# Expert biases: from a matmul per slot to rows gathered and added by VectorE

### Which function is being tuned?

```python
def _L1_ffn_ref(x, Wr, br, W1, b1, W2, b2):
    ...
    for e in range(E):
        h = jax.nn.relu(t @ W1[e] + b1[e])
        y = h @ W2[e] + b2[e]
        out = out + combine[:, e:e + 1] * y
    return out.reshape(orig_shape)

def _L2_ffn_ref(x, Wg, Wgu, bgu, Wd, bd):
    ...
    gu = jnp.einsum('nd,edh->enh', xf, Wgu) + bgu[:, None, :]
    g, u = jnp.split(gu, 2, axis=-1)
    h = jax.nn.silu(g) * u
    eo = jnp.einsum('enh,ehd->end', h, Wd) + bd[:, None, :]
    out = jnp.einsum('end,ne->nd', eo, comb)
    return out.reshape(b, t, d)
```

### Which lines change?

The bias matmuls, their tables and the preparation of those in the first layer go. Per slot, GpSimd gathers the slot's bias row onto all 128 partitions, once for the up bias (4 KB per partition) and once for the down bias (1 KB). VectorE adds the up bias while it moves PSUM to SBUF, and the down bias in the place of the copy of y; ScalarE applies its function from SBUF. The up bias has two buffers in L1_ffn and four in L2_ffn, the down bias two. In L1_ffn ScalarE's conversion of a weight chunk now stands ahead of the function of the chunk before it. Some semaphores are shared by the stages.

```diff
@@ moe_tensor: up
                     for kb in range(KD):
-                        product(pe, psum[:, c, :], pairs(xt_hi, xt_lo)(slice(None), parity, kb, slice(None)),
-                                pairs(up_hi_of[x][parity], up_lo_of[x][parity])(slice(None), kb, cols), kb == 0, False)
-                    pe.matmul(psum[:, c, :], one(sel_rows[:, e, :]), bias_rows24[:, cols], start=False, stop=True).then_inc(
-                        s.h_ready, 1)
+                        ins = product(pe, psum[:, c, :], pairs(xt_hi, xt_lo)(slice(None), parity, kb, slice(None)),
+                                      pairs(up_hi_of[x][parity], up_lo_of[x][parity])(slice(None), kb, cols), kb == 0, kb == KD - 1)
+                    ins.then_inc(s.h_ready, 1)
@@ down_
-                pe.matmul(o, one(sel_rows[:, e, :]), bias_rows24[:, 1024:1024 + D], start=False, stop=True).then_inc(s.y_ready, 1)
+                ins.then_inc(s.y_ready, 1)
@@ moe_scalar: active, step
-                a.wait_ge(s.h_ready, begun["h_ready"] + k * 2 + c + 1)
+                a.wait_ge(s.h_biased, begun["h_biased"] + k * 2 + c + 1)
                 if x == "L1_ffn":
-                    a.activation(slot_h[:, c * BANK:(c + 1) * BANK], psum[:, c, :], ACT.Relu).then_inc(s.h_kept, 1)
+                    cols = slice(c * BANK, (c + 1) * BANK)
+                    a.activation(slot_h[:, cols], slot_h[:, cols], ACT.Relu).then_inc(s.h_kept, 1)
                 else:
-                    a.activation(slot_silu[:], psum[:, 0, :], ACT.Silu).then_inc(s.silu_kept, 1)
+                    a.activation(slot_silu[:], slot_h[:, BANK:2 * BANK], ACT.Silu).then_inc(s.silu_kept, 1)
...
                 else:
+                    if not last:
+                        up_hi(k + 1, 0, 1 - parity)
                     active(k, 0)
                     if not last:
-                        up_hi(k + 1, 0, 1 - parity)
+                        up_hi(k + 1, 1, 1 - parity)
                     active(k, 1)
-                    if not last:
-                        up_hi(k + 1, 1, 1 - parity)
                     split_down(k, first)
@@ moe_vector
+            def biased(k, c, at, loads):
+
+                if c == 0:
+                    v.wait_ge(s.up_bias_loaded[at], begun["up_bias"][at] + (loads + 1) * 16)
+                v.wait_ge(s.h_ready, begun["h_ready"] + k * 2 + c + 1)
+                to = c if x == "L1_ffn" else 1 - c
+                v.tensor_tensor(slot_h[:, to * BANK:(to + 1) * BANK], psum[:, c, :],
+                                bias_ring[at][:, c * BANK:(c + 1) * BANK], ALU.add).then_inc(s.h_biased, 1)
...
-                v.wait_ge(s.h_ready, begun["h_ready"] + k * 2 + 2)
-                v.tensor_tensor(slot_h[:, 0:BANK], psum[:, 1, :], slot_silu[:], ALU.mult).then_inc(s.h_kept, 1)
+                v.wait_ge(s.h_biased, begun["h_biased"] + k * 2 + 2)
+                v.tensor_tensor(slot_h[:, 0:BANK], slot_h[:, 0:BANK], slot_silu[:], ALU.mult).then_inc(s.h_kept, 1)
...
-                v.tensor_copy(slot_y[:, parity, :], psum[:, 5, 0:D]).then_inc(s.y_kept, 1)
+                v.wait_ge(s.down_bias_loaded[parity], begun["by_parity"][parity] + (half + 1) * 16)
+                v.tensor_tensor(slot_y[:, parity, :], psum[:, 5, 0:D], bias_down[parity][:], ALU.add).then_inc(s.y_kept, 1)
...
                 if not last:
                     keep_x(k + 1, 1 - parity)
+                biased(k, 0, at, loads)
+                if x == "L1_ffn":
+                    biased(k, 1, at, loads)
+                if not last:
                     up_lo(k + 1, 0, 1 - parity)
                 if x == "L2_ffn":
+                    biased(k, 1, at, loads)
                     gated(k)
                 if not last:
                     up_lo(k + 1, 1, 1 - parity)
@@ moe_pool
+            ring = UP_BIASES[x]
+
+            def load_up_bias(k):
+
+                p.indirect_dma_start(bias_ring[k % ring], None, d[MOE[x][1]],
+                                     bass.IndirectOffsetOnAxis(slot_expert[:, k:k + 1].bitcast(U32), 0)).then_inc(
+                    s.up_bias_loaded[k % ring], 16)
+
+            def load_down_bias(k, parity):
+
+                p.indirect_dma_start(bias_down[parity][:], None, d[MOE[x][3]],
+                                     bass.IndirectOffsetOnAxis(slot_expert[:, k:k + 1].bitcast(U32), 0)).then_inc(
+                    s.down_bias_loaded[parity], 16)
...
+            for k in range(2):
+                load_up_bias(k)
+                load_down_bias(k, k)
             for k in range(SLOTS):
                 if k == 0:
                     p.wait_ge(s.x_turned, begun["x_turned"] + 1)
                     load(2, 0)
+                    for early in range(2, ring):
+                        load_up_bias(early)
                 if k + 3 < SLOTS:
                     p.wait_ge(s.x_turned, begun["x_turned"] + k + 2)
                     load(k + 3, (k + 3) % 2)
+                if k + ring < SLOTS:
+                    p.wait_ge(s.h_biased, begun["h_biased"] + 2 * k + 2)
+                    load_up_bias(k + ring)
                 p.wait_ge(s.y_kept, begun["y_kept"] + k + 1)
                 store(k, k % 2)
+                if k + 2 < SLOTS:
+                    load_down_bias(k + 2, k % 2)
```

More of the change, by code:

```diff
@@ L115, in build @@
         first, second = choice[:, 0], choice[:, 1]
-        expert_pick = keep("expert_pick", [P, E])
         gate = keep("gate", [P, TILES, 2])
@@ L234, in build @@
         made = Area(z.at)
-        split_f = made("split_f", [80, 2, 3, P])
-        split_b = made("split_b", [80, 2, 3, P], BF16)
         before = made("before", [P, P])
@@ L241, in build @@
         expert_w = m("expert_w", [P, E * 4096])
-        sel_rows = m("sel_rows", [P, E, P], BF16)
-        bias_rows24 = m("bias_rows24", [P, 1024 + D], BF16)
+        bias_up = m("bias_up", [P, 2, 1024])
+        bias_down1 = m("bias_down1", [P, D])
         router_raw = m("router_raw", [P, KD, E])
@@ L262, in build @@
         down_hi = m2("down_hi", [P, 4, D], F32R)
+        bias_up_more = Area(m2.at - 4 * 4 * D)("bias_up_more", [P, 2, 1024])
         down_lo = m2("down_lo", [P, 4, D], F32R)
@@ L272, in build @@
         ht_rest = m6("ht_rest", [P, BANK])
+        bias_down = [m6("bias_down0", [P, D]), bias_down1]
         assert max(m5.at, m6.at) <= shared_at
@@ L341, in build @@
         mask_dram = nc.dram_tensor("mask_dram", [NP, N], BF16).ap()
-        bias_scratch = nc.dram_tensor("bias_scratch", [2, 3, E * 10, P], BF16).ap()
         stage_done = sem("stage_done")
@@ L450, in build @@
             r_loaded = sem("moe_r_loaded")
-            b_spread = sem("moe_b_spread")
+            x_loaded = [sem(f"moe_x_loaded{i}") for i in range(2)]
+            y_stored = [sem(f"moe_y_stored{i}") for i in range(2)]
+            up_bias_loaded = [sem(f"moe_up_bias_loaded{i}") for i in range(4)]
+            down_bias_loaded = [sem(f"moe_down_bias_loaded{i}") for i in range(2)]
             item_ready = sem("moe_item_ready")
@@ L465, in build @@
             down_loaded = sem("moe_down_loaded")
-            sel_ready = sem("moe_sel_ready")
+            h_biased = sem("moe_h_biased")
             w_hi = sem("moe_w_hi")
@@ L483, in build @@
         for x in moe_layers:
[L484 to L487, removed]
+            ml[x] = ms
         if moe_layers:
             y_loaded = [sem(f"y_loaded{i}") for i in range(NG)]
-            b_loaded = sem("b_loaded")
-            b_split = sem("b_split")
-            b_placed = sem("b_placed")
         class zs:
@@ L1255, in first_vector @@
                     v.tensor_tensor(zw_lo[:], zw_raw[:], zw_hi[:].bitcast(F32), ALU.subtract).then_inc(s.w_step, 1)
-            if moe_layers:
-                split_biases(v)
             v.wait_ge(ns.w_split, 1)
@@ L1403, in build @@
         TURNS = list(range(0, TILES, 2))
+        UP_BIASES = {"L1_ffn": 2, "L2_ffn": 4}
         H_CHUNKS_OF = {"L1_ffn": 2, "L2_ffn": 1}
         SPLIT_DOWN = {"L1_ffn": True, "L2_ffn": False}
-        moe_counts = dict(w_loaded=16 * E, down_loaded=16 * E, b_spread=16 * 6, sel_ready=2, item_ready=len(TURNS) + 1, item_hi=len(TURNS),
+        moe_counts = dict(w_loaded=16 * E, down_loaded=16 * E, h_biased=2 * SLOTS, item_ready=len(TURNS) + 1, item_hi=len(TURNS),
                           logits=1, gap=1, gap_exp=1, chosen=1, counted=1, placed=1, rows_stored=16, hot_ready=2, mapped=1,
@@ L1412, in build @@
             mb[x] = {name: i * n_ for name, n_ in moe_counts.items()}
-            mb[x].update(r_loaded=32 * i)
+            mb[x].update(r_loaded=32 * i, by_parity=[16 * i * ((SLOTS + 1) // 2), 16 * i * (SLOTS // 2)])
+            mb[x]["up_bias"] = mb[x]["by_parity"] + [0, 0]
         def load_router(q, x):
@@ L1420, in load_router @@
                     s.r_loaded, 16)
[L1422 to L1443, removed]
         def load_up(q, x, e):
@@ L1454, in build @@
                     "L2_ffn": min(E, (k_at - shared_at) // (4 * UP)) if "L2_gnn" in stages else 0}
```

(55 more changed lines are left out.)

### What did one profiled run look like?

One profiled execution on the slowest core, in us unless ns is written; L12 is line 12 of the kernel. 1 busy time (PEld: TensorE's weight loads), 2 busy tenths in 40 slices (PEclk: granted clock), 3 DMA queues, 4 the chain that ended last, 5 costly groups with the idle time before them and its releaser, 6 DMA issues.

```text
span 1301.7 us, 20236 instructions
## 1 busy us (share of the span) xinstructions
PE 1101.3 (85%) x6536; PEld 952.8 (73%) x6568; DVE 792.3 (61%) x1746; ACT 557.3 (43%) x911; POOL 336.0 (26%) x286
## 2 busy tenths in 40 slices
PE   6669997399999964897599998499989995888998
PEld 4548997288888853897377776389978994778886
DVE  8876565666666638674666664744554676554443
ACT  1134333276777633772355563343333343443110
POOL 2141331122332212540133332013302233061011
PEclk9869998599999985897699999699999997889999
DMA  8503833611111122605211111422114212041010
GB/s 292 185 3 117 306 105 104 224 33 32 32 38 34 32 78 88 255 22 184 74 49 44 44 46 54 154 68 78 43 65 160 83 35 101 1 122 32 25 33 29
DMA packets 58330, 114.14 MB, mean 88 GB/s; under 512 B 8919, under 2 KB 40069, under 8 KB 57493
## 3 DMA queue, kind: packets, MB, share of 16 engines
q1 hardware_dynamic: 47764, 90.58, 20.3%
q0 software_dynamic: 7648, 19.77, 4.8%
q10 hardware_dynamic: 2848, 2.88, 0.6%
HBM read 91.26 MB, written 21.95 MB: 87 GB/s over the span
## 4 chain that ended last, share of the span: by engine, by line
PE 61%; issue 16%; DVE 9%; DMA 5%; POOL 4%; ACT 2%; SPq 1%; POOLq 0%; another core or an unknown queue 0%; DVEq 0%; ACTq 0%
PE psum L571 14%; PE psum L573 13%; PE psum L572 13%; PE psum L1577 7%; PE psum L750 3%; PE psum L1560 3%; POOL probs L1068 3%; PE psum L1175 2%; DMA x_rows<-normed 2%; PE psum L1553 1%; DVE normed L595 1%; PE psum L1540 1%; POOL sorted_rows L2410 1%; DVE stats L578 1%; PE psum L622 1%
## 5 line engine op out<-in xcount | busy, mean ns | idle before, releaser
L1797 DVE TENSOR_TENSOR w_up_lo<-expert_w,w_up_hi 128x1024 fp32r<-128x1024 f32 x116 | 142.0, 1225 | 82.0 <-ACT w_up_hi L1627 78.2
L968 DVE TENSOR_TENSOR pt_lo<-psum,pt_hi 128x512 fp32r<-128x512 f32 x132 | 81.1, 641 | 138.3 <-ACT pt_hi L861 138.3
L1068 POOL TENSOR_TENSOR probs<-probs,adj_rows 128x1354 f32<-128x1354 f32 x33 | 96.0, 2908 | 250.7 <-ACT probs L831 250.7
L571 PE MATMUL psum<-values_hi,pt_hi 128*128 128x256 f32 x484 | 142.7, 295 | 12.7 <-DVE pt_lo L968 12.6
L861 ACT CAST pt_hi<-psum 128x512 fp32r<-128x512 f32 x132 | 68.7, 551 | 183.3 <-PE psum L750 175.4
L1627 ACT CAST w_up_hi<-expert_w 128x1024 fp32r x116 | 121.3, 1048 | 42.0 <-DVE target_row L1787 26.7
L573 PE MATMUL psum<-values_hi,pt_lo 128*128 128x256 f32 x484 | 137.8, 285 | 0.0
L572 PE MATMUL psum<-values_lo,pt_hi 128*128 128x256 f32 x484 | 137.4, 284 | 0.0
L1886 POOL DMA_INDIRECT y_rows<-slot_y,target_row x58 | 57.3, 988 | 270.7 <-DVE slot_y L1824 270.7
L1577 PE MATMUL psum<-expert_w,ht_rest 128*128 x464 | 110.4, 381 | 0.8 <-ACT ht_rest L1656 0.8
L571 PE MATMUL psum<-w_up_hi,xt_hi 128*128 128x512 f32 x232 | 108.9, 469 | 1.5 <-issue 1.1
(11 more groups left out here) (409 smaller groups left out, 2834.6 us busy)
## 6 DMA issues: line engine op xcount, KB each, us to landing
adj_rows<-in_adj SPq DMA_DIRECT2D x30, 677.0 KB, 4.6
expert_w<-in_L_ffn_W SPq DMA_DIRECT2D x16, 1024.0 KB, 10.5
expert_w<-in_L_ffn_Wgu SPq DMA_DIRECT2D x8, 1024.0 KB, 8.4
adj_t_rows<-in_adj_t SPq DMA_DIRECT2D x10, 677.0 KB, 8.0
gathered<-y_rows SPq DMA_DIRECT2D x8, 512.0 KB, 5.7
expert_w<-in_L_ffn_Wd SPq DMA_DIRECT2D x8, 512.0 KB, 10.2
routed_raw<-in_f_routed_out SPq DMA_DIRECT2D x4, 1024.0 KB, 9.1
mask_dram<-mask_bias SPq DMA_DIRECT2D x10, 338.5 KB, 6.3
```

The lines of the kernel that those rows point to most:

```text
L571: eng.matmul(o, lhs[0], rhs[0], start=start, stop=False)
L968: v.tensor_tensor(pt_lo[:, n_ % NPT, 0:w_ * P], psum[:, turn_bank(x, n_), 0:w_ * P], pt_hi[:, n_ % NPT, 0:w_ * P].bitcast(F32), ALU.subtra ...
L1068: ins = p.tensor_tensor(probs[:, r % NPROB, 0:N], probs[:, r % NPROB, 0:N], adj_rows[:, r % NADJ, :], ALU.mult)
L1797: v.tensor_tensor(up_lo_of[x][parity][:, :, cols], up_w[:, e, :, cols].rearrange("p o k n -> p (o k) n"), up_hi_of[x][parity][:, :, cols]. ...
```

### How long did it take before?

| | |
|---|---|
| time, median of 3 | 1305.48 us |
| profiled execution: its time, its span | 1303.41 us, 1301.7 us |
| TensorE busy, of the span | 1101.3 us (85%) |
| VectorE, ScalarE, GpSimd busy | 792.3, 557.3, 336.0 us |
| slot_x gathers (L1882), 58 | 65.2 us, mean 1124 ns |
| y_rows scatters (L1886), 58 | 57.3 us, mean 988 ns |
| one slot of L1_ffn: group L1577 begins at 384.23 and, three slots on, at 406.99 | 7.59 us |
| one slot of L2_ffn: L1577 begins at 705.42 and, four slots on, at 728.55 | 5.78 us |

### What was expected?

The prediction took TensorE to bound both expert stages. It counted 11 us gained in the first and 6 us lost in the second, 5 us gained in sum: 1300 us, range 1286 to 1316.

### Faster or slower?

The kernel now needs 0.91% more time.

The changed kernel takes 1316.74 us (median of 4, 1314.39 to 1321.26); the kernel before took 1305.81 us beside it. The ratio is 1.0091, with a 95% interval of 1.0061 to 1.0121: 0.9% slower. The profiled execution after took 1321.26 us, the slowest of the four, with a span of 1319.5 us.

A forecast was written before the change was run, and what follows sets the result against it.

The forecast's parts named there:

- Matmuls removed, 0.57 us per slot: Both expert stages: three bf16 bias matmuls per slot leave TensorE's path, 16.5 us per stage, 33 us in all.
- I let the stage keep 11 us: First expert stage: VectorE at 6.5 us in a slot of at least 7.02 lets 11 of 16.5 us stay.
- It has some slack: Second stage, x gather on GpSimd: x issued at 744.17 is used at 747.99, so some delay was thought bearable.
- the 6 us of loss put on it: Second stage: down-bias gather of about 1.3 us ahead of x and a later y copy, counted as 6 us lost.
- the way to the other side: Second stage: x late every slot, 6.2 us each, 13 us lost; first stage gains only 6: 1312 us; slower 0.34.
- The addition and the gating stand one behind the other: Second stage, VectorE: with a subtraction ahead, both precede TensorE's turn of h; 5.2 us in 5.2, gain eaten.

### Why was the prediction wrong?

The forecast was 1300 us, 5 us faster, with a range up to 1316; measured were 1316.74 us, 11 us slower. The main cause: in the second expert stage the gather of x is issued too late by GpSimd, which now has four indirect DMA issues per slot in one order, and x stands behind the down-bias gather. With the down-bias gather moved behind x, and nothing else, the kernel took 1299.9 us, 17 us less than as changed.

- **Matmuls removed, 0.57 us per slot: right.** In the first stage TensorE stayed busy all the time and a slot went from 7.59 to 7.04 us. I let the stage keep 11 us; it kept 16.3 (233.3 to 217.0 us). VectorE at 87% had room enough.
- **"It has some slack" (the x gather in the second stage), and the 6 us of loss put on it: the step that failed.** The stage lost 29.9 us (179.2 to 209.1 us). The slack was about 1.0 us; ahead of x came a down-bias gather of 1.27 us with its gap, and a y copy that comes later. The mechanism was named, as the way to the other side, with 6.2 us per slot (12 us for 29 slots, where I wrote 13); it came with 6.9. In this order the x gather that follows the store of one slot's y is turned ahead of the y copy two slots on, so the chain spans two slots: y copy, store, down bias, x gather, landing, turn of x, up product, additions and gating, y copy. From the end of a y copy to the turn of that x pass 6.26 us (704.67 to 710.93), and from a turn of x to the end of the y copy behind it 7.29 us (704.19 to 711.48), together 13.55 us for two slots. I named the down-bias gather and the later y copy, and put a guess on them instead of closing this loop. Of its terms, the additions ahead of the y copy are some 0.5 us per slot: without them, in the changed order, a slot took 6.39 us and the kernel 1306.4. One term I did not have at all: the x issue itself grew from 0.97 to 1.54 us on average (with the down-bias gather behind x it took 1.00 us again, and that is part of the 17 us).
- **"The addition and the gating stand one behind the other", so the gain there is eaten: right, but that is not the only limit.** With x early enough a slot still takes 6.05 to 6.07 us, 0.3 above the kernel before, and TensorE waits about 0.6 us per slot for the gated h. But with x gathered ahead of the down bias and the two additions left out as well, the kernel took 1297.4 us, no clear change from 1299.9, and GpSimd had almost no idle time beyond its gaps of 0.30 us. Four issues of 0.99 to 1.41 us on average and four gaps are 6.0 us per slot there, above the 5.78 us that a slot took before. With the additions in place GpSimd rested 1.2 us per slot (27.6 us in 23 waits) for the y copy, so by the waits VectorE's chain set the 6.07 us there. I took GpSimd's issues as an order only, and never added them up against the slot.
- **Bytes: no clear part in it.** The half megabyte of up bias per slot looks like the cost of the change. With a quarter of it the kernel took 1315.8 us.

So 17 to 19 us of the kernel's time are the late x, by the two kernels that put x ahead of the down bias; in their profiles the second stage is 21.1 and 22.7 us shorter than as changed. With x ahead of both the store and the down bias the change pays after all: 1297.6 us, 0.65% less than the kernel before (interval 0.4 to 0.9%). What is left of the loss, 0.3 us per slot over the kernel before, has two limits at nearly the same height: VectorE's additions ahead of the turn of h, and, when those are taken away, GpSimd's four issues. In the first stage nothing waits for x: its slot is 7.04 us long, and the four issues there, with their gaps, are 6.3 us (350 to 440 us). What the second stage would do with fewer issues and the additions in place was not tried.

### What carries over to other kernels?

Before work is moved to an engine that only issues DMAs, add its issues and gaps up against the shortest period of the loop, and follow the buffer chain all the way round: an added issue counts wherever it stands ahead of a gather that another engine waits for. Where a queue is in order, put the transfer with the least slack first. In the shorter loop a small matmul on the full engine was cheaper than a transfer per slot through an engine that looked idle, at 26% of the span; in the longer loop it was not.

### What was not expected of the hardware?

The issue of an indirect DMA on GpSimd was longer when it began beside VectorE's subtraction of two SBUF tiles. In one slot of the second stage the subtraction runs from 707.12 to 708.35 and the x issue from 707.51 to 709.17, 0.82 us beyond its end. One slot earlier the same holds (the changed kernel's timeline):

```profile
700.46 1.89 POOL L1863 DMA_INDIRECT slot_x<-x_rows,source_row  x1 [0.30 <-issue]
...
700.31 1.23 DVE L1756 TENSOR_TENSOR w_up_lo<-expert_w,w_up_hi 128x1024 fp32r<-128x1024 f32 x1 [0.46 <-issue]
```

The subtraction ends at 701.54 and the issue at 702.35, 0.81 us later. All 16 x issues from 640 to 790 us that began at least 0.05 us inside such a subtraction ended 0.80 to 0.82 us after it. An x issue that began at 741.80, ahead of the subtraction at 741.91, took 0.95 us, and a down-bias issue that began at 706.23, beside an addition that reads PSUM (706.12 to 706.81), took 0.97. In the first stage the up-bias issue meets the same subtractions, and takes 1934 ns on average (350 to 440 us). So an issue on GpSimd took 0.94 to 2.0 us, by where VectorE stood; no run took the subtraction away to test it.

The Trainium skill, page "SBUF — State Buffer", section "Who interferes with whom", says that a VectorE instruction with two SBUF inputs contends with a GpSimd instruction that reads SBUF. These rows agree in what they show: the x gather takes its indices from SBUF, and its issue ends 0.8 us after such an instruction.
